# Remainders of the keyed queries on GpSimd, from a second copy by ScalarE

## The diff under test

ScalarE copies pairs 1 to 6 of the keyed queries out of PSUM twice, rounded and unrounded (`qk_raw`, two buffers), which frees the bank; GpSimd subtracts the two in SBUF. VectorE keeps the remainders of pairs 0 and 7. GpSimd also rounds the fourth group of context rows, which ScalarE did before. Waits follow.

```diff
--- before.py
+++ after.py
@@ -165,6 +165,7 @@
         wo0 = Arena(nc, y_at, A.at).take("wo0_sb", (P, H // 2, D))
         z_sq = [A.take("z_sq0", (P, 4, 2, GRP))]
         ctxT1_hi.append(A.take("ctxT1_hi1", (P, HALF), F32R))
+        qk_raw = Arena(nc, A.at, qk_at).take("qk_raw", (P, 2, 512))
         dT_lo2 = A.take("dT_lo2", (P, 1024), F32R)
         A = Arena(nc, qk_at, ctx_at)
         ctxT0_hi = A.take("ctxT0_hi", (P, CTX), F32R)
@@ -297,6 +298,7 @@
         chain = sem("dve_chain")
         q0_psum, q0_sb = sem("q0_psum"), sem("q0_sb")
         qk_psum, qk_hi_done, qk_lo_done = sem("qk_psum"), sem("qk_hi_done"), sem("qk_lo_done")
+        qk_kept, qk_lo_dve, row_hi = sem("qk_kept"), sem("qk_lo_dve"), sem("row_hi")
 
 
         splitT_hi, splitT_lo, splitT_pool = sem("splitT_hi"), sem("splitT_lo"), sem("splitT_pool")
@@ -421,6 +423,18 @@
             b, g = c // 4, c % 4
             return engine.tensor_tensor(qbd[:, b, g, :, :], bc(q1s[:, g, b * S:(b + 1) * S], 1, 4),
                                         bc(headsel[:], 2, S), ALU.mult)
+
+        QK_DVE = (0, H // 2 - 1)
+
+        def qk_split(n):
+
+            if n in QK_DVE:
+                return qk_lo_dve, QK_DVE.index(n) + 1
+            return qk_lo_done, n
+
+        def qk_free(n):
+
+            return (qk_lo_dve, QK_DVE.index(n) + 1) if n in QK_DVE else (qk_kept, n)
 
         LAG = 6
         ON_DVE = (53, 55, 57, 59)
@@ -585,7 +599,7 @@
 
                 if i:
                     pe.wait_ge(load["wqk1"], 32)
-                    pe.wait_ge(qk_lo_done, 2 * i - 1)
+                    pe.wait_ge(*qk_free(2 * i - 2))
                 else:
                     pe.wait_ge(load["wq"], 16)
                 for t in range(2):
@@ -599,7 +613,7 @@
                     pe.wait_ge(load["wk"], 16)
                 pe.wait_ge(q0_sb, n // 2 + 1)
                 if n >= 2 and n % 2 == 0:
-                    pe.wait_ge(qk_lo_done, n)
+                    pe.wait_ge(*qk_free(n - 1))
                 for j in range(2):
                     last = mm(qk_bank(n)[:, j * T:(j + 1) * T], wk0_t[:, 2 * n + j, :],
                               q0T[:, n // 2 % 2, n % 2, :], start=True, stop=True)
@@ -627,7 +641,8 @@
 
                 pr, d = m // 4, m % 4
                 if d == 0 and pr < 2:
-                    pe.wait_ge(qk_lo_done, H // 2)
+                    pe.wait_ge(*qk_free(H // 2 - 2))
+                    pe.wait_ge(*qk_free(H // 2 - 1))
                 if d == 0 and pr >= 2:
                     pe.wait_ge(o_copied, pr - 1)
                 if pr % 8 == 0:
@@ -695,7 +710,7 @@
             keep_warm(1, 3)
             for step in range(NHS):
                 if step < H and step % 2 == 0:
-                    pe.wait_ge(qk_lo_done, step // 2 + 1)
+                    pe.wait_ge(*qk_split(step // 2))
                 w = step - LAG
                 scores(step, 0)
                 if step in (0, 1, 3, 4):
@@ -1061,6 +1077,10 @@
             def copy_qk(n):
                 act.wait_ge(qk_psum, n + 1)
                 copy(qk_pair(qk_hi, n), qk_bank(n)).then_inc(qk_hi_done, 1)
+                if n not in QK_DVE:
+                    if n >= 3:
+                        act.wait_ge(*qk_split(n - 2))
+                    copy(qk_raw[:, n % 2, :], qk_bank(n)).then_inc(qk_kept, 1)
 
             copy_xnT(0)
             split_T(0, 0)
@@ -1134,8 +1154,8 @@
                     if step == LAG - 2:
                         d_round(0)
                     exp_half(step, 1)
-                if step < CH:
-                    split_n(0, step)
+                if step in (0, 2, 3):
+                    split_n(0, (0, 0, 1, 2)[step])
                 if LAG <= step < LAG + CH:
                     split_T(1, step - LAG)
                 if H + 1 <= step <= H + CH:
@@ -1288,17 +1308,36 @@
             def split_n(b, g):
 
                 hi_t, lo_t, src = ctx_part(b, g)
-                pool.wait_ge(split_hi, CH * b + g + 1)
+                pool.wait_ge(split_hi, (CH - 1) * b + g + 1)
                 nc.gpsimd.tensor_tensor(lo_t, src, hi_t, ALU.subtract).then_inc(split_lo, 1)
 
             pool.wait_ge(load["ident"], 16)
             nc.gpsimd.tensor_copy(ident_bf[:], ident[:]).then_inc(ident_done, 1)
-            for g in range(CH):
-                split_n(0, g)
-                if g == 1:
-                    pool.wait_ge(load["small"], 16 * N_SMALL)
-                    nc.gpsimd.tensor_tensor(xb[:], x[:], bc(bias_rows[:, 0:D], 1, B), ALU.add).then_inc(xb_done, 1)
-                    nc.gpsimd.tensor_scalar(neg_nbias[:], nbias[:], -1.0, None, ALU.mult).then_inc(zeroed, 1)
+            def qk_rest(n):
+
+                pool.wait_ge(qk_kept, n)
+                pool.wait_ge(qk_hi_done, n + 1)
+                nc.gpsimd.tensor_tensor(qk_pair(qk_lo, n), qk_raw[:, n % 2, :], qk_pair(qk_hi, n),
+                                        ALU.subtract).then_inc(qk_lo_done, 1)
+
+            qk_rest(1)
+            pool.wait_ge(load["small"], 16 * N_SMALL)
+            nc.gpsimd.tensor_tensor(xb[:], x[:], bc(bias_rows[:, 0:D], 1, B), ALU.add).then_inc(xb_done, 1)
+            nc.gpsimd.tensor_scalar(neg_nbias[:], nbias[:], -1.0, None, ALU.mult).then_inc(zeroed, 1)
+            qk_rest(2)
+            split_n(0, 0)
+            qk_rest(3)
+            hi_t, lo_t, src = ctx_part(0, CH - 1)
+            pool.wait_ge(load["ctx0"], 64)
+            nc.gpsimd.tensor_copy(hi_t, src).then_inc(row_hi, 1)
+            qk_rest(4)
+            split_n(0, 1)
+            qk_rest(5)
+            split_n(0, 2)
+            pool.wait_ge(row_hi, 1)
+            nc.gpsimd.tensor_tensor(lo_t, src, hi_t, ALU.subtract).then_inc(split_lo, 1)
+            qk_rest(6)
+            pool.wait_ge(qk_lo_done, H // 2 - 2)
 
             for m in range(ND):
                 if m in ON_DVE:
@@ -1411,7 +1450,7 @@
 
             def qk_rest(n):
                 dve.wait_ge(qk_hi_done, n + 1)
-                v.tensor_tensor(qk_pair(qk_lo, n), qk_bank(n), qk_pair(qk_hi, n), ALU.subtract).then_inc(qk_lo_done, 1)
+                v.tensor_tensor(qk_pair(qk_lo, n), qk_bank(n), qk_pair(qk_hi, n), ALU.subtract).then_inc(qk_lo_dve, 1)
 
             for c in range(CH):
                 hi_t, lo_t, src = ctxT_part(0, c)
@@ -1452,12 +1491,10 @@
                 w = step - LAG
                 if step < NHS:
                     half_max(step, 0)
-                if step in (2, 3, 5):
-                    qk_rest((0, 0, 3, 4, 0, 7)[step])
+                if step == 5:
+                    qk_rest(7)
                 if 1 <= step < NHS - 1:
                     square(step - 1, 0)
-                if step in (0, 1, 3, 4):
-                    qk_rest((1, 2, 0, 5, 6)[step])
                 if step < NHS:
                     link(half_max(step, 1))
                     at = 2 * (step % 2)
```

## The computation

```python
q = layernorm(x) @ Wq
k, v = split((ctx @ Wkv), 2)
q, k, v = heads(q), heads(k), heads(v)
attn = softmax(einsum('bhid,bhjd->bhij', q, k) * 64 ** -0.5)
x = x + merge(einsum('bhij,bhjd->bhid', attn, v)) @ Wo + bo
# then: rotary attention, 8 experts, masked cross attention,
# self attention, 16 experts (top 8), each behind a layernorm
```

## Where the time went without the edit

| | before |
|---|---|
| median of 3 runs | 437.86 us (437.82 to 439.83) |
| profiled execution | 439.88 us, span 438.1 us, granted clock 0.984 |
| TensorE (PE) busy | 406.0 us, 93% of the span |
| VectorE (DVE) busy | 327.4 us, 75% |
| ScalarE (ACT) busy | 270.8 us, 62% |
| GpSimd (POOL) busy | 224.1 us, 51% |
| 22 to 26 us: PE, DVE, ACT, POOL busy | 3.37, 3.96, 3.01, 0.02 of 4.00 us |
| 38 to 42 us: PE, DVE, ACT, POOL busy | 2.47, 3.96, 2.55, 0.79 of 4.00 us |
| 60 to 80 us: PE, DVE, ACT, POOL busy | 20.00, 17.77, 15.81, 18.98 of 20.00 us |

### Profiler output for the unedited kernel

The page is one execution under the profiler, slowest core; times in us unless marked ns, Lnnn a source line. Parts: engine busy times, 40 slices in busy tenths (PEclk is TensorE's granted clock), DMA queues, the critical chain, the costliest instruction groups (busy, mean ns, idle before and its releaser), DMA issues.

```text
span 438.1 us, 8291 instructions
## 1 busy us (share of the span) xinstructions
PE 406.0 (93%) x3230; PEld 337.0 (77%) x3230; DVE 327.4 (75%) x523; ACT 270.8 (62%) x396; POOL 224.1 (51%) x135
## 2 busy tenths in 40 slices
PE   8987999999999999998999898999799999966996
PEld 6865899999988999998987355855578888844795
DVE  5799888888888898885635756614899999943764
ACT  4477788777877777886522365110399999933243
POOL 0132799997789987775420463300266466400024
PEclk9999999999999999999999899999999999988899
DMA  7939887879999786877961007999700000010000
GB/s 221 291 100 206 200 180 159 196 180 206 210 208 203 160 181 153 203 163 184 419 254 45 0 2 153 206 204 205 306 1 3 3 3 3 1 34 0 1 1 13
DMA packets 20279, 59.82 MB, mean 137 GB/s; under 512 B 6160, under 2 KB 7952, under 8 KB 18320
## 3 DMA queue, kind: packets, MB, share of 16 engines
q1 hardware_dynamic: 20240, 59.30, 55.1%
HBM read 19.30 MB, written 0.13 MB: 44 GB/s over the span
## 4 chain that ended last, share of the span: by engine, by line
PE 66%; DVE 15%; issue 7%; ACT 7%; DMA 2%; POOL 2%; SPq 1%; POOLq 0%; ACTq 0%; DVEq 0%
PE ps L643 6%; PE ps L645 6%; PE ps L644 6%; PE ps L621 5%; PE ps L622 5%; PE ps L623 5%; PE ps L1005 3%; PE ps L576 3%; PE ps L911 3%; DVE w_ring L1589 3%; PE ps L932 3%; PE ps L868 3%; PE ps L877 3%; DVE max L1435 3%; DVE y_sq L1425 2%
## 5 line engine op out<-in xcount | busy, mean ns | idle before, releaser
L387 POOL TENSOR_TENSOR dT_lo<-z_sq,dT_hi 128x1024 fp32r<-128x1024 f32 x56 | 133.2, 2398 | 30.9 <-ACT dT_hi L1034 30.8
L1099 ACT ACTIVATE y_sq<-ps,nmax 128x1024 f32<-128x1024 f32 x64 | 70.8, 1111 | 40.5 <-DVE nmax L1464 38.6
L1435 DVE TENSOR_REDUCE max<-ps 128x1 f32<-128x1024 f32 x64 | 77.9, 1217 | 19.5 <-PE ps L623 19.5
L643 PE MATMUL ps<-dT_hi,ctx_hi 128*128 128x256 f32 x256 | 74.3, 290 | 1.7 <-POOL dT_lo L387 1.7
L1425 DVE STREAM_TRANSPOSE y_sq<-y_sq 128x1024 f32<-128x1024 f32 x60 | 74.0, 1234 | 0.0
L645 PE MATMUL ps<-dT_hi,ctx_lo 128*128 128x256 f32 x256 | 72.4, 283 | 0.0
L644 PE MATMUL ps<-dT_lo,ctx_hi 128*128 128x256 f32 x256 | 72.3, 283 | 0.0
L1589 DVE SCALAR_TENSOR_TENSOR w_ring<-ps,neg_nbias,cap 128x1024 f32<-128x1024 f32 x56 | 67.6, 1276 | 2.3 <-PE ps L911 2.1
L1034 ACT ACTIVATE dT_hi<-z_sq 128x1024 fp32r<-128x1024 f32 x60 | 61.5, 1058 | 2.7 <-PE ps L645 2.5
L1236 ACT ACTIVATE p_ring<-w_ring,nbias_sb 128x1024 f32<-128x1024 f32 x56 | 62.1, 1144 | 1.5 <-DVE w_ring L1589 0.8
L621 PE MATMUL ps<-ctxT_hi,qk_hi 128*128 128x512 f32 x128 | 52.5, 410 | 3.7 <-ACT y_sq L1099 3.5
(11 more groups left out here) (208 smaller groups left out, 643.9 us busy)
## 6 DMA issues: line engine op xcount, KB each, us to landing
z_sq<-y_sq SPq DMA_DIRECT2D x240, 128.0 KB, 2.4
w_sb<-in_w SPq DMA_DIRECT2D x2, 2048.0 KB, 15.6
kstack<-k_hi SPq DMA_DIRECT2D x16, 256.0 KB, 8.5
kstack<-k_lo SPq DMA_DIRECT2D x16, 256.0 KB, 9.7
ctx_raw<-in_ctx_nat SPq DMA_DIRECT2D x8, 256.0 KB, 7.5
ctxT_raw<-in_ctx_t SPq DMA_DIRECT2D x1, 2048.0 KB, 8.8
wg_sb<-in_wg SPq DMA_DIRECT2D x1, 1088.0 KB, 7.6
wu_sb<-in_wu SPq DMA_DIRECT2D x1, 1088.0 KB, 9.9
```

The lines of the kernel that those rows point to most:

```text
L387: return engine.tensor_tensor(d_ring(dT_lo, m), z_chunk(m), d_ring(dT_hi, m), ALU.subtract)
L643: mm(acc, hi[:, k, :], dT_hi[m % 3][:, cols], start=(k == 0), stop=False)
L1099: nc.scalar.activation(out_t, keys, ACT.Exp, bias=nmax[:, hs % 2:hs % 2 + 1], scale=SCALE0, accum_out=rowsum[:, hs, p:p + 1]).then_inc(exp ...
L1435: return v.tensor_reduce(max2[:, 2 * (hs % 2) + p:2 * (hs % 2) + p + 1], slot(2 * hs + p), AX.XY, ALU.max)
```

## Expected

The prediction took VectorE to bound the kernel's first steps, with TensorE the limit from about 44 us. About 2.5 us gained by step 4, less some 0.2 us, gave 437.9 - 2.3 = 435.6 us, range 434.3 to 437.3 us.

## Measured

Change in run time: -0.7%.

The changed kernel took 435.65 us (median of 9 runs, 434.70 to 437.58) against 438.60 us for the kernel before in the same session (median of 9, 437.82 to 440.80). The ratio is 0.993 with a 95% interval from 0.9908 to 0.9951: faster by 0.7%, or by 2.1 to 4.0 us.

The account below looks back on a forecast made before the run.

Parts of the forecast that it names:

- VectorE bounded the first steps: From 21.9 to 41.1 us almost every piece of the chain of waits was taken to be VectorE's maxima, transposes or remainders.
- ScalarE's load: Rival in the opening: ScalarE takes VectorE's place as limit and the time stays at 437.9 us; no separate chance given.
- The early release of the PSUM banks: Follow-up rival: it makes the gain, so remainders back on VectorE leave step 6 near 40.7 us; no chance given.
- The likeliest case: Whole kernel faster by over 0.5%, chance 0.54; within 0.5% had 0.40, slower by over 0.5% had 0.06.
- The sum of four remainders on the chain, 2.43 us: Remainders behind pair 2's stand on the chain of waits with 0.60 + 0.60 + 0.58 + 0.65 = 2.43 us.
- step 4's exponentials about 2.5 us earlier: In steps 3 and 4 VectorE stays the limit and most of the sum comes through, about 2.5 us by step 4.
- pair 2's remainder: Not among the four counted on the chain, since it ends against a copy of ScalarE.
- a gain of about 0.4 us: Step 2: a second copy behind pair 4's fills the gap VectorE's earlier maximum would open, leaving only about 0.4 us.
- the 0.6 us that would have undone the gain: Strongest way to no gain: each raw copy of pairs 3 to 6 delays its exponential by 0.6 us; no separate chance.
- Some 0.2 us lost again at the spread: First pair's spread by DMA and the rounding behind it move earlier by a little less, losing some 0.2 us.
- The gain stays until the end: From about 44 us TensorE has no gap, so whatever the opening is shortened by should stay until the end.

## Afterwards

### Why the prediction was right, with two terms off

**The cause.** VectorE bounded the first steps, and six remainders of about 0.6 us left it. With the remainders put back on VectorE, while ScalarE's second copy and GpSimd's rounding stayed, the kernel took 442.20 us against 439.27 before the change. (That it lost more than the gain is VectorE's waits for the raw copies and two remainders that grew to 0.9 us.) With two of the six put back as they had been, step 6's first scores began at 42.07 us, about midway between the changed kernel's 40.69 and the 43.44 of before.

Two rivals fall away. ScalarE's load doesn't set where the opening ends: without its six raw copies step 6 began at 40.76 us, no earlier, and with one more rounding on it at 41.00. The early release of the PSUM banks isn't the gain either: it stayed in the run that lost everything, and before the change no wait of TensorE for a remainder is listed from 14 to 50 us. Beside its waits for exponentials it has this one line:

```profile
PE ps L604 <- ACT q0T L1034: 0.4, 1, 0.4
```

**The time.** 435.6 us had been forecast, from 434.3 to 437.3; 435.65 was measured. The likeliest case was faster by over 0.5%, and it was 0.7%. That the time agrees to 0.05 us is luck: the forecast took 2.3 us off 437.9 us, the median of three runs, but the nine runs of before had 438.60 us and the change took off 2.95. The two misses, 0.7 and 0.65 us, cancel.

**The sum of four remainders on the chain, 2.43 us, and step 4's exponentials about 2.5 us earlier: mis-sized.** They came 3.14 us earlier, at 36.91 instead of 40.05 us. (The 2.5 was also more than the 2.43 of which only most was to come through.) The missing term is pair 2's remainder. It was left out because it ended against a copy of ScalarE; but VectorE does its work in order, so the maximum behind it waited too. VectorE's timeline before the change, and the same maximum after it:

```profile
21.18 0.69 DVE L1414 TENSOR_TENSOR qk_lo<-ps,qk_hi 128x512 fp32r<-128x512 f32 x1 [0.22 <-ACT qk_hi L1034]
21.78 1.22 DVE L1435 TENSOR_REDUCE max<-ps 128x1 f32<-128x1024 f32 x1
```

```profile
20.91 1.18 DVE L1474 TENSOR_REDUCE max<-ps 128x1 f32<-128x1024 f32 x1
```

With the remainder and the wait ahead of it gone, the maximum began 0.87 us earlier, and step 1's exponential at 22.69 instead of 23.28 us, 0.59 us earlier. For step 2 a gain of about 0.4 us had been forecast, as ScalarE's second copy would stand ahead of its exponential. It was 0.97 us: the 0.59 of step 1 and 0.38 more. The reason given for so little holds: VectorE's maximum there came 1.50 us earlier (25.68 instead of 27.18 us), and without any raw copies the exponential began another 0.48 us earlier. Steps 3 and 4 added 1.50 and 0.67 us. A raw copy did not cost their exponentials the 0.6 us that would have undone the gain: without the copies they came only 0.17 and 0.18 us earlier.

**Some 0.2 us lost again at the spread: the right place, twice the size.** The first pair's spread began 1.50 us earlier, at 25.78 instead of 27.28 us, while step 4's exponentials came 3.14 us earlier, so it became the later of the two. ScalarE waited 0.28 us for the first pair's last transfer, and between step 4's exponential and step 6's first scores the lead fell from 3.14 to 2.75 us. Without any raw copy on ScalarE this wait was 0.52 us and the scores began at 40.76 us, so the spread's issuing and landing now hold the opening.

**The gain stays until the end: not fully so in the traces.** The next table follows the lead of the changed kernel over the one before.

| place (start us, before and after) | lead |
|---|---|
| first scores of step 6: 43.44, 40.69 | 2.75 |
| exponential at the transfers behind the second half's context rows: 124.12, 122.12 | 2.00 |
| weight loads of the output projection: 222.9, 220.9 | 2.0 |
| masked attention's first weight load: 314.0, 310.4 | 3.6 |
| span: 438.1, 434.8 | 3.3 |

The exponential of the second line waits for a spread transfer, 1.84 us before and 2.59 us after. TensorE's waits from 115 to 140 us show the price; first the kernel before:

```profile
PE ps L643 <- POOL dT_lo L387: 1.0, 1, 1.0
```

and the changed one:

```profile
PE ps L658 <- POOL dT_lo L389: 1.7, 1, 1.7
```

Over all six traces that exponential's wait lay between 1.84 and 2.79 us. It was 1.91 us where the lead at step 6 was 1.4 us, and 2.36 to 2.61 us in the three kernels with a lead of 2.4 us or more. But it was longest in the kernel that ran latest, so it doesn't simply follow the lead. Whether the 0.75 us belong to the change stays open.

The 1.6 us between the projection and the masked attention are TensorE's clock. The windows of the kernel before (window, then busy us of PE, PEld, DVE, ACT, POOL, granted clock, DMA share, GB/s):

```profile
244.00:248.00 4.00, 1.85 (x5) 0.34 (x3) 3.94 (x4) 3.04 (x6) 3.26 (x2) 0.97 0.00 0
248.00:252.00 4.00, 4.00 (x6) 1.85 (x7) 2.40 (x4) 0.00 (x0) 0.00 (x0) 0.60 0.00 0
```

and of the changed kernel:

```profile
244.00:248.00 4.00, 2.18 (x6) 1.06 (x6) 3.92 (x5) 1.09 (x2) 1.34 (x1) 1.00 0.00 0
248.00:252.00 4.00, 4.00 (x10) 1.65 (x9) 3.03 (x3) 2.10 (x2) 1.10 (x1) 1.00 0.00 0
```

In both, TensorE idles for about half of a stretch while VectorE works; before the change the clock then fell for a time from 2.4 to 1.2 GHz (0.60 on average over 248 to 252 us), after it didn't. It fell in three of the six traces: before the change, with two remainders put back and with all six put back, the three that reached this place latest. From the copy of ScalarE that begins at 244.39 us before the change to the sum of VectorE at 264.49 us, these three took 20.0 to 20.2 us and the other three 18.5. The clock falls again between 388 and 412 us in both kernels (lowest 0.50 before, over 404 to 408 us, and 0.57 after, over 400 to 404 us), and the lead moves there between 3.9 and 2.8 us; the 3.3 us at the end aren't the opening's alone.

The fall at 248 us isn't what carries the measured gain. At equal granted clock over a whole run the kernels compare like this (before from the 27 runs of the later session):

| granted clock | before, us | after, us | difference of medians |
|---|---|---|---|
| 0.996 | 437.79, 438.07, 438.34 | 435.60, 435.67 | 2.4 |
| 0.994 | 437.56, 437.60 | 434.70, 434.86, 435.49 | 2.7 |
| 0.992 | 438.13, 438.13, 438.49, 439.74, 440.55, 440.83 | 436.57, 437.58 | 2.0 |
| 0.991 | 438.02, 438.17, 438.87 | 435.65 | 2.5 |
| 0.987 | 439.27, 439.62, 439.87, 439.93 | 437.18 | 2.6 |

2.0 to 2.7 us at the same clock is the opening's 2.75 us, less a little; runs of one kernel at one mean clock still differ by up to 2.7 us. The changed kernel with one rounding put back on ScalarE, run in the same session as the 27, lies 1.8 to 3.0 us below them at the seven clocks that both have. The rest of the 2.95 us may be the clock: it was 0.993 in the mean of the changed kernel's runs and 0.990 in the 27. But the 2.95 us were measured against nine other runs, whose clocks are not known, so this is not shown. Whether the earlier opening itself keeps that clock fall away was not tried.

### What to carry to other kernels

Read the limit from the stage: over the span TensorE is 93% busy, and yet six remainders of 0.6 us taken off VectorE brought 2.75 us, in the one stretch in which VectorE was 3.96 of 4.00 us busy and TensorE waited. Count a piece of work on an in-order engine even if another engine's result ended last ahead of it, since all that stands behind it waits too. After such a gain look for the queue that now leads the chain, here the issuing of transfers at 0.63 us each, before taking more work off the old limit.

### What the runs showed of the hardware

VectorE's subtraction of 128x512 took 0.65 to 0.69 us with one operand in PSUM and one in SBUF. With both in SBUF, in the run that put the remainders back on VectorE but read ScalarE's copy, it took 0.67 to 0.69 us alone, but 0.91 and 0.89 us where it began during a subtraction of GpSimd, and the GpSimd subtraction that began during the second took 1.72 us instead of 1.28. The Trainium skill, "SBUF — State Buffer", section "Who interferes with whom", says that a VectorE instruction with two SBUF inputs contends with a GpSimd instruction that reads SBUF. The Trainium skill, "SBUF — State Buffer", section "SBUF: two separate sides", says that of two such instructions the one that starts first holds the shared pair of ports for its whole length and the other is blocked. The direction agrees; the size only roughly, as the first long remainder overlapped 0.36 us of GpSimd's work and grew by 0.24.

With one operand in PSUM nothing of this shows. In the run with two remainders put back, VectorE subtracted wholly within one of GpSimd's subtractions, and neither was longer than alone:

```profile
36.58 0.69 DVE L1451 TENSOR_TENSOR qk_lo<-ps,qk_hi 128x512 fp32r<-128x512 f32 x1
```

```profile
36.14 1.28 POOL L1312 TENSOR_TENSOR ctx_lo<-ctx_raw,ctx_hi 128x512 fp32r<-128x512 f32 x1 [4.16 <-ACT ctx_hi L1050]
```

The Trainium skill, "SBUF — State Buffer", section "Who interferes with whom", says that a VectorE instruction with at most one SBUF input, outside the modes that use both ports, does not contend with GpSimd. These two rows agree, and so does the changed kernel: from 22 to 26 us GpSimd was busy for 3.88 of 4.00 us, against 0.02 before, and VectorE's maxima and transposes kept their 1.18 and 1.23 us. GpSimd's remainders cost VectorE nothing here.
